# Two narrow attentions with a lookahead across units, and their sums split into two pieces of 256 columns

## The edit

The projections, the splitting and the attention become one phase. A step's sums are two pieces of 256 columns: the first at the end of its own step, the second after the first score matmul of the next. There are three buffers of probabilities, three banks for scores (used in turn by all heads) and three for maxima. Chunks run 11 steps ahead of the steps, four to a step through all units after a ramp of 16 (causal) or 7 per step, and are grouped by half units (512 queries). Before the first step only the first half's chunks are done, 16 in the causal attention and 32 in the other. The maxima are reduced already negated; their splitting goes to GpSimd, the copy of the sums to ScalarE. Stacks have 75 rows, nothing is cleared, and the rows of ones come from an input. The columns of the query and key weights are reordered on the host so that a unit's keys are one DMA of GpSimd's queue and its queries six of SyncE's. All loops over units are written out. New lines, cut (most removed lines are in the code above):

```diff
-    ROWS, STACK = 9 * DH, 96
+    ROWS, STACK = 9 * DH, 9 * DH + 3
...
+    BANKS = 3
+    AHEAD = 11
...
+    in_unit = [(Q, k) for Q in range(NQ) for k in range(4 * Q + 4 if causal else TB)]
...
+    steps = [(u, Q, k) for u in range(U) for Q, k in in_unit]
...
+    chunks = [(h, j, qq, c) for h, (u, Q) in enumerate(halves) for qq in range(4) for j in range(HG)
+              for c in range(2) if not causal or c * W < (4 * Q + qq + 1) * P]
+    chunks_to = [sum(1 for c in chunks if c[0] <= h) for h in range(len(halves))]
+    ramp = 16 if causal else 7
+    def chunks_until(t):
+        return min(len(chunks), 4 * (t + 1 + AHEAD), chunks_to[0] + ramp * (t + 1))
+    turn_at = [min(t for t in range(-1, NSTEPS) if chunks_until(t) >= n) + 1 for n in chunks_to]
...
+            probs = m.sb("probs", [P, 3, HG, W])
...
+            s_ps = m.ps("s_ps", [P, BANKS, W])
+            m_ps = m.ps("m_ps", [P, BANKS, W])
+            o_ps = m.ps("o_ps", [P, W])
+            misc = m.ps("misc", [P, W])
...
+                    def load_q(u):
+                        r, b, g = u % R, u % B, u // B
+                        if u >= R:
+                            sp.wait_ge(scores_full, (u - R + 1) * NS * HG)
+                        for Q in range(NQ):
+                            for a in range(3):
+                                src = q_dram[b, Q, a, g * DH:(g + 1) * DH].rearrange("d j n -> d (j n)")
+                                sp.dma_start(qs[r][3 * DH * a:3 * DH * (a + 1), Q, :, :].rearrange("p h n -> p (h n)"),
+                                             src[:, None, :].to_broadcast([DH, 3, HG * W])).then_inc(q_in[r], 16)
...
+                    def load_k(u):
+                        r, b, g = u % R, u % B, u // B
+                        if u >= R:
+                            pool.wait_ge(scores_full, (u - R + 1) * NS * HG)
+                        src = k_dram[b, g * DH:(g + 1) * DH].rearrange("d c j n -> (d c) (j n)")
+                        pool.dma_start(ks[r][0:ROWS, :, :].rearrange("p h n -> p (h n)"),
+                                       src[None, :, :].to_broadcast([3, 3 * DH, HG * S])).then_inc(k_in[r], 16)
...
+                            pool.wait_ge(shift_in, 48 * (h - 1))
+                        nc.gpsimd.tensor_copy(high, whole)
+                        pool.drain()
+                        nc.gpsimd.tensor_tensor(shift_rest[:], whole, high, ALU.subtract)
+                        pool.drain()
+                        nc.gpsimd.tensor_copy(mid, shift_rest[:])
+                        pool.drain()
+                        nc.gpsimd.tensor_tensor(low, shift_rest[:], mid, ALU.subtract).then_inc(shift_ready, 1)
+                    store_k(0)
+                    load_k(0)
+                    fill(0)
+                    store_k(1)
+                    load_k(1)
+                    fill(1)
+                    nc.gpsimd.tensor_tensor(x[:], x[:], b_row[:, 1:2, :].to_broadcast([P, NT, P]), ALU.add)
+                    pool.drain()
+                    if residual is not None:
+                        nc.gpsimd.tensor_tensor(x[:], x[:], residual[:], ALU.add)
+                    load_k(2)
+                    load_k(3)
+                    split(0)
...
+                    def maximum(i):
+                        h, j, qq, c = chunks[i]
+                        u, Q = halves[h]
+                        if i >= BANKS:
+                            pe.wait_ge(max_taken, i - BANKS + 1)
+                        qt = 4 * Q + qq
+                        end = width(Q, qq, c)
+                        diagonal = causal and c * W <= qt * P < (c + 1) * W
+                        mm = nc.tensor.matmul(m_ps[:, i % BANKS, 0:end], qs[u % R][0:ROWS, Q, j, qq * P:(qq + 1) * P],
...
+                        mm.then_inc(max_full, 1)
...
+                    def scores(t, j):
+                        u, Q, k = steps[t]
+                        i = t * HG + j
+                        h = NQ * u + Q
+                        lo = left(Q, k)
+                        if i >= BANKS:
+                            pe.wait_ge(exp_done, i - BANKS + 1)
...
+                        mm = nc.tensor.matmul(s_ps[:, i % BANKS, lo:W], ks[u % R][:, j, k * P:(k + 1) * P],
+                                              qs[u % R][:, Q, j, lo:W], start=True, stop=not diagonal)
...
+                        mm.then_inc(scores_full, 1)
+                    def add_sums(t, part):
+                        u, Q, k = steps[t]
...
+                        lo, hi = max(left(Q, k), part * W // 2), (part + 1) * W // 2
+                        if lo >= hi:
+                            return
+                        if k == 0 and h:
+                            pe.wait_ge(sums_moved, h)
+                        if (Q, k) == in_unit[0]:
+                            pe.wait_ge(v_in, u + 1)
+                        pe.wait_ge(exp_done, (t + 1) * HG)
                         for j in range(HG):
+                            mm = nc.tensor.matmul(o_ps[32 * j:32 * j + 32, lo:hi], vb[u % B][:, k, j, :],
+                                                  probs[:, t % 3, j, lo:hi], start=(k == 0 and part == 0),
+                                                  stop=(t == last_step[h] and part == 1))
+                        if part == 1:
+                            mm.then_inc(sums_added, 1)
...
+                    pe.wait_ge(v_moved, NG)
+                    pe.wait_ge(q_in[0], 96)
+                    pe.wait_ge(k_in[0], 16)
+                    for i in range(chunks_until(-1)):
+                        maximum(i)
+                    turn_max(0)
+                    pe.wait_ge(qk_moved, 8)
+                    for j in range(HG):
+                        scores(0, j)
+                    for t in range(NSTEPS):
+                        now = range(chunks_until(t - 1), chunks_until(t))
...
+                        for j in range(HG):
+                            if t + 1 < NSTEPS:
+                                scores(t + 1, j)
+                            for i in now[j * len(now) // HG:(j + 1) * len(now) // HG]:
+                                maximum(i)
+                            if j == 0 and t:
+                                add_sums(t - 1, 1)
+                            if j == 1:
+                                for h in range(1, len(halves)):
+                                    if turn_at[h] == t:
+                                        turn_max(h)
+                        for h in range(len(halves)):
+                            if last_step[h] + 2 == t:
+                                turn_sums(h)
+                        add_sums(t, 0)
+                    add_sums(NSTEPS - 1, 1)
+                    turn_sums(len(halves) - 1)
...
+                    for t, (u, Q, k) in enumerate(steps):
+                        lo = left(Q, k)
+                        h = NQ * u + Q
+                        for j in range(HG):
+                            i = t * HG + j
+                            act.wait_ge(scores_full, i + 1)
+                            if j == 0 and t >= 3:
+                                act.wait_ge(sums_added, t - 2)
+                            nc.scalar.activation(probs[:, t % 3, j, lo:W], s_ps[:, i % BANKS, lo:W], ACT.Exp,
+                                                 scale=SCALE).then_inc(exp_done, 1)
+                        if h and t == first_step[h] or t == NSTEPS - 1:
+                            done = h - 1 if t < NSTEPS - 1 else h
+                            act.wait_ge(sums_added, last_step[done] + 1)
+                            if done >= 2:
+                                act.wait_ge(misc_full, use_of["sums", done - 2] + 1)
+                            nc.scalar.copy(sums[:, done % 2, :], o_ps[:]).then_inc(sums_moved, 1)
...
+                    def maximum(i):
+                        h, j, qq, c = chunks[i]
+                        u, Q = halves[h]
+                        dve.wait_ge(max_full, i + 1)
+                        nc.vector.tensor_reduce(part_max[:, h % 2, c, 4 * j + qq:4 * j + qq + 1],
+                                                m_ps[:, i % BANKS, 0:width(Q, qq, c)], AX_X, ALU.max,
+                                                negate=True).then_inc(max_taken, 1)
+                        if i + 1 == chunks_to[h]:
+                            dve.drain()
+                            nc.vector.tensor_tensor(neg_max[:, h % 2, :], part_max[:, h % 2, 0, :],
+                                                    part_max[:, h % 2, 1, :], ALU.min).then_inc(neg_max_ready, 1)
...
+                    rest(0)
+                    rest(1)
+                    low(0)
+                    low(1)
+                    move_v(0)
+                    move_v(1)
+                    rest(2)
+                    rest(3)
+                    move_v(2)
+                    move_v(3)
+                    low(2)
+                    low(3)
+                    for i in range(chunks_until(-1)):
```

(178 more changed lines are left out.)

378 lines of the change are left out of this document (96 added, 282 removed).

## The computation

```python
q, k, v = (split_heads(q), split_heads(k), split_heads(v))     # b, 16, 1024, 8
dots = jnp.einsum('bhid,bhjd->bhij', q, k) * scale
dots = jnp.where(causal_mask, mask_value, dots)                # layer 0 only
attn = jax.nn.softmax(dots, axis=-1)
out = jnp.einsum('bhij,bhjd->bhid', attn, v)
```

## Where the time went without the edit

| | before |
|---|---|
| time, median of 3 runs | 4104.08 us (4096.59 to 4105.94) |
| the profiled execution | 4110.38 us, span 4108.6 us |
| mean granted TensorE clock over the span | 0.892 of full |
| busy: PE / DVE / ACT / POOL | 3342.6 / 2492.9 / 1790.2 / 356.1 us |
| causal attention: first projection, first maximum, last maximum of unit 0, its maxima split | 19.1, 72.6, 104.0, 106.6 us |
| causal attention: units 0 and 1 done | 147.7, 187.5 us |
| second attention: its last norm starts, its clearing of buffers on GpSimd starts, unit 0 done | 898.4, 934.5, 1066.0 us |
| the next stage's norm | 1468.6 us |

### Its profile

One profiled execution on the slowest core, in us unless ns is written; L12 is line 12 of the kernel. 1 busy time (PEld: TensorE's weight loads), 2 busy tenths in 40 slices (PEclk: granted clock), 3 DMA queues, 4 the chain that ended last, 5 costly groups with the idle time before them and its releaser, 6 DMA issues. The chain is left out here.

```text
span 4108.6 us, 62437 instructions
## 1 busy us (share of the span) xinstructions
PE 3342.6 (81%) x22609; PEld 1560.7 (38%) x22609; DVE 2492.9 (61%) x4478; ACT 1790.2 (44%) x3296; POOL 356.1 (9%) x428
## 2 busy tenths in 40 slices
PE   4888834975999943755479999999899899999997
PEld 1333312631222232644334444444455444444443
DVE  6765796257777564334256666666633377766676
ACT  0455420011666710322246665656422265666564
POOL 2000420001000025341300000000000000000000
PEclk6999865795999976988779999999899899999998
DMA  2100100001000023931510000000000000000000
GB/s 71 37 25 13 43 0 0 1 13 60 18 20 24 1 113 99 259 106 42 151 42 11 12 7 11 12 11 11 12 16 15 26 12 12 12 12 12 12 11 13
DMA packets 120693, 141.53 MB, mean 34 GB/s; under 512 B 17512, under 2 KB 99448, under 8 KB 119160
## 3 DMA queue, kind: packets, MB, share of 16 engines
q1 hardware_dynamic: 100480, 112.50, 9.0%
q0 software_dynamic: 6144, 12.86, 1.1%
q10 hardware_dynamic: 13824, 12.64, 1.1%
HBM read 82.44 MB, written 37.75 MB: 29 GB/s over the span
## 5 line engine op out<-in xcount | busy, mean ns | idle before, releaser
L897 DVE TENSOR_REDUCE a_neg_max<-a_s_ps 128x1 f32<-128x1024 f32 x512 | 627.0, 1225 | 195.8 <-PE a_s_ps L764 195.6
L764 PE MATMUL a_s_ps<-a_keys,a_q_own 64*128 64x512 f32 x1024 | 556.9, 625 | 42.4 <-issue 32.1
L865 ACT ACTIVATE a_probs<-a_s_ps,a_neg_max 128x1024 f32<-128x1024 f32 x512 | 573.0, 1119 | 12.9 <-DVE a_neg_max L897 12.9
L907 DVE COPY a_probsT<-a_t_ps 128x512 f32<-128x512 f32 x512 | 354.0, 691 | 348.0 <-PE a_t_ps L842 347.9
L832 PE MATMUL a_o_ps<-a_probsT,a_values 128*64 128x512 f32 x2048 | 553.7, 617 | 9.5 <-DVE a_probsT L907 5.3
L764 PE MATMUL a_s_ps<-a_keys,a_q_swap 64*128 64x512 f32 x1024 | 557.1, 625 | 0.0
L876 ACT COPY a_probsT<-a_t_ps 128x512 f32<-128x512 f32 x512 | 299.5, 585 | 497.8 <-PE a_t_ps L842 491.3
L842 PEld LDWEIGHTS a_t_ps<-all_ident,a_probs 64*128 64x128 f32 x8192 | 294.9, 138 | 418.2 <-issue 414.7
L326 DVE TENSOR_REDUCE a2m_part_max<-a2m_m_ps 128x1 f32<-128x512 f32 x512 | 320.3, 684 | 100.7 <-PE a2m_m_ps L313 97.5
L531 ACT ACTIVATE a2m_probs<-a2m_s_ps 128x512 f32<-128x512 f32 x512 | 278.4, 602 | 225.0 <-PE a2m_s_ps L363 217.9
L842 PE MATMUL a_t_ps<-all_ident,a_probs 64*128 64x64 f32 x8192 | 365.0, 229 | 0.3 <-DVE a_probsT L907 0.3
(11 more groups left out here) (443 smaller groups left out, 4586.5 us busy)
## 6 DMA issues: line engine op xcount, KB each, us to landing
a_q_swap<-a_q_own SPq DMA_DIRECT2D x64, 256.0 KB
f3q_slots<-f3qt_zeros SPq DMA_DIRECT2D x12, 816.0 KB, 10.2
f3ql_block_rows<-f3q_slots SPq DMA_DIRECT2D x36, 272.0 KB, 4.2
f3ql_w<-in_f_qkv_w ACTq DMA_DIRECT2D x72, 128.5 KB
f3ql_w<-in_f_qkv_w SPq DMA_DIRECT2D x72, 128.5 KB
f3q_results<-f3ql_result SPq DMA_DIRECT2D x36, 256.0 KB, 3.9
a0m_qs<-a_q_parts SPq DMA_DIRECT2D x96, 48.0 KB
a0m_ks<-a_k_parts SPq DMA_DIRECT2D x32, 144.0 KB
```

Of the source, the lines that this page charges most:

```text
L764: mm = nc.tensor.matmul(s_ps[:, n % 2, half * W:(half + 1) * W], q[half], keys[b][half * DH:(half + 1) * DH, 0 if shared_keys else e, :], ...
L865: nc.scalar.activation(probs[:, n % 4, :], s_ps[:, n % 2, :], ACT.Exp, bias=neg_max[:, n % 4:n % 4 + 1], accum_out=den[:, at % 4, n % 4:n ...
L897: nc.vector.tensor_reduce(neg_max[:, n % 4:n % 4 + 1], s_ps[:, n % 2, :], AX_X, ALU.max, negate=True).then_inc(max_ready, 1)
L907: nc.vector.tensor_copy(probsT[:, group % 2, :, c * P + DH:(c + 1) * P], t_ps[:, 1, :].rearrange("p (k n) -> p k n", n=DH)).then_inc(moved ...
```

## Forecast, written ahead of the run

TensorE was taken to become the limit at about 3.05 us a step of the second attention. Savings of 60 (second attention), 50 (causal loop) and 90 us (starts) sum to 200, giving 3905 us, 8 times in 10 between 3855 and 3965.

## Measured

Run time went up by 4.5%.

The change makes the kernel slower: 4288.02 us (median of 4 runs, 4269.34 to 4322.96) against 4105.01 us (4096.59 to 4106.56), a ratio of 1.0453 with a 95% interval of 1.042 to 1.0486. The profiled execution took 4322.96 us, the longest of the four. The head of its page shows that TensorE is busy for longer (3599.4 us, before 3342.6) at a lower mean granted clock (0.827, before 0.892), with VectorE and ScalarE nearly unchanged.

What follows compares the result with a forecast made beforehand.

Steps and rivals of the forecast that it cites:

- A step of the second attention takes 3.05 to 3.15 us, bound by TensorE: Second attention's loop: TensorE becomes the limit, 128 steps at 3.05 to 3.15 us instead of 3.65, saving about 60 us.
- A half block costs about 0.57 us: Sums of a step: each piece of half width takes about 0.57 us, two 1.13, against 0.99 for one whole block.
- Eight causal units at about 32 us save 50 us: Causal loop: a unit goes from 39.8 us to about 32 by TensorE's columns, so eight save about 50 us.
- The first steps begin 45 us earlier in each stage: Start of both stages: causal first step at 62 us instead of about 108, the second stage the same 45; together 90.
- The strongest way to the other side, 4165 us, by half blocks at full price and late keys: Both loops and starts: half blocks cost 0.99 us each, loops lose about 60 us, starts gain nothing; chance of slower 0.03.

## Afterwards

### Why the prediction was wrong

A step is 128 keys by 512 queries; in the second attention a half has 8 steps and a unit 16. A half's shift is the negated maxima of its queries, which TensorE needs for the half's first scores.

The kernel was forecast at 3905 us, 200 us faster, and took 4288.02, slower by 4.5%. The main cause is TensorE's clock: in the two narrow attentions the mean granted clock fell from 0.99 and 0.98 to 0.62 and 0.74, and their loops grew from 445 to 633 and from 310 to 381 us. It takes two things of the change together. Waits of 1.2 to 4 us for a half's shift, which arrives late with a lead of 11 steps, drop the clock to its lower level; and the second piece of the sums between the scores keeps it there, for 10 to 157 us at a time in the second attention, and makes more of these waits bring a fall (there 8 of 8, against 3 of 15 with the pieces back to back). With both pieces back to back the kernel took 4006.33 us (one run), with the sums in one block 4015.77, with the waits removed by a lead of 13 steps 4065.95, with one block and that lead 3973.35.

- *A step of the second attention takes 3.05 to 3.15 us, bound by TensorE.* This is the step that failed. That TensorE becomes the limit was right, and at full clock a step took 3.21 us (51.37 us a unit of 16 steps, with the lead of 13), a little over the range. But all its durations were read at full clock and the forecast never asked whether the clock would stay there; at the lower level a step took 5.66 us, and over the whole loop 4.95 us on average (633 / 128). About three quarters of the 633 us of the loop ran at that level (a mean clock of 0.62 is 1 - 0.5 x 0.76).
- *A half block costs about 0.57 us.* At full clock the next matmul starts 0.58 us after a piece (1104.70 to 1105.28), so this held for pieces that stand apart. Still the split cost more than reckoned: at full clock a unit of the second attention took 51.37 us with the pieces apart and 46.64 with one block, both with the lead of 13, 0.30 us a step where 0.14 had been reckoned. That is a price of the place again and not of the narrower pieces: back to back the two took 1.00 us (1130.01 to 1131.01), as the one block did (1158.81 to 1159.81).
- *Eight causal units at about 32 us save 50 us.* With one block and a lead of 13 a causal unit took 32.3 us, so the sum over TensorE's columns was right in size for that kernel. With the pieces as the change has them and a lead of 13 a causal unit took 34.6 us at full clock. In the changed kernel its units took 42 to 61 us for the same reason as in the other stage.
- *The first steps begin 45 us earlier in each stage.* They came about 25 and 30 us earlier. Most of the miss is GpSimd's order: the first split of maxima stands behind the additions to x and the loads of two more units. Moving it ahead, in the kernel with one block and a lead of 13, cut the wait for it by 16.5 and 15 us and the time from 3973.35 to 3946.55 us.
- *The strongest way to the other side, 4165 us, by half blocks at full price and late keys.* The direction was the right one, the reason was not: the split cost 0.30 us a step at full clock, not a second block's 0.99. No rival about the clock was weighed, though the profile of the kernel before already held a hint: from 975 to 1000 us TensorE was busy for 21.77 of 25 us at a granted clock of 0.50, so being busy did not bring the full clock (the row below: window, length, busy us of PE, PEld, DVE, ACT and POOL, granted clock, DMA share, GB/s).

```profile
975.00:1000.00 25.00, 21.77 (x37) 3.77 (x36) 23.29 (x37) 0.00 (x0) 0.00 (x0) 0.50 0.00 1
```

What stays open is what exactly raises the clock. Putting the second piece one pair of matmuls later gave 4166.8 us, between the two extremes, but its waits in the second attention were also shorter (0.75 to 1.30 us but for the last), and with one block and a lead of 13 eleven wide matmuls in a row, 4.8 us, did not raise it in the first steps. Nor does the order of matmuls fix the moment: with one block, that lead and GpSimd's split moved ahead, TensorE had the same order and the clock rose 10 us behind the second attention's first scores, where it had taken 48. Shown is that the place of the same instructions makes the large difference (4288.02 against 4006.33 us, the latter from one run; one block, four runs, 4015.77), not which property of the place. The stack's rows, 75 and 72 where the kernel before had 96, were not varied; they cannot be the cause alone, as the kernels with one block kept these stacks and ran at a clock of 0.94 to 0.99 in the second attention.

### What to carry to other kernels

Where a change makes TensorE the limit, read its clock as part of the sum: a row of durations taken at full clock holds only if no wait drops the clock and the order of matmuls lets it come back. After a change look at the granted clock of the stage before anything else; a busy share near 100% with a clock of 0.50 is a loss and not a full engine. Here narrow matmuls (32 columns of weights) were better kept together than strewn between wide ones, and a transfer that gates a step should be issued early enough that it never makes TensorE wait.

### What the runs showed of the hardware

- TensorE stayed at half clock for 157 us while it was busy all the time (1230 to 1387 us of the kernel after), and for 160 us with the lead of 13.
- In the second attention of the kernel after all six waits of 1.2 to 1.5 us were followed by a fall of the clock; with one block only 3 of the 14 waits of 1.2 to 1.4 us were, and with the second piece one pair later the one of 1.30 us was not.
- All nine rises in the second attention of the kernel after, and the one with the lead of 13, came within 4 us of the start of four transposes of 128 columns. Three of nine rises in the causal loop did not, nor did the first ones of the second attention with one block, so the transposes are not needed for a rise.
- GpSimd stood still for 9.39 and 10.46 us at a drain soon after it had issued transfers of 576 KB each; that these caused it was not tested.
